# Splitting the row maxima on GpSimd in place of VectorE

## What was changed

The four operations of `shift` are issued by GpSimd, the copies as `tensor_scalar` with 1.0 and 0.0. `rowmax` has two halves used in turn, so that VectorE's first maximum of a unit waits for the split of two units ago. The order of GpSimd names `place` and `parts` with other lags and `shift` between them.

```diff
 AT_DVE_ORDER = stages(
-    "shift-- bias max0- max1- max2- max3- max4- outputs--- max5- max6- result--- max7- ")
+    "bias max0- max1- max2- max3- max4- outputs--- max5- max6- result--- max7- ")
 AT_POOL_ORDER = stages(
-    "place--- parts-- ")
+    "place- shift-- parts ")
...
-             "shift_parted": ("dve", 1), "pv_done": ("pe", 4), "o_taken": ("dve", 1), "vals_done": ("dve", 1)}
+             "shift_parted": ("pool", 1), "pv_done": ("pe", 4), "o_taken": ("dve", 1), "vals_done": ("dve", 1)}
...
-        rowmax = sb("at_rowmax", [P, 2, 8])
+        rowmax = sb("at_rowmax", [P, 2, 2, 8])
...
+                elif kind == "shift":
+
+                    wait(pool, "max_read", g, 7)
+                    wait(pool, "shift_filled", g - 1)
+                    passed(pool)
+                    rows = rowmax[:, par % 2]
+                    shift_link(copy(mpart[:, :, 0, :], rows), g, 1)
+                    shift_link(nc.gpsimd.tensor_tensor(mrest[:, :, :], rows, mpart[:, :, 0, :], ALU.subtract), g, 2)
+                    passed(pool)
+                    shift_link(copy(mpart[:, :, 1, :], mrest[:, :, :]), g, 3)
+                    nc.gpsimd.tensor_tensor(mpart[:, :, 2, :], mrest[:, :, :], mpart[:, :, 1, :],
+                                            ALU.subtract).then_inc(S["shift_parted"], 1)
...
-                        wait(dve, "shift_parted", g - 1)
-                    nc.vector.reduce_max(rowmax[:, :, n], slot("max", n)[:, :, :], AX.X).then_inc(S["max_read"], 1)
-                elif kind == "shift":
-
-                    wait(dve, "max_read", g, 7)
-                    wait(dve, "shift_filled", g - 1)
-                    link(nc.vector.tensor_copy(mpart[:, :, 0, :], rowmax[:, :, :]))
-                    link(nc.vector.tensor_tensor(mrest[:, :, :], rowmax[:, :, :], mpart[:, :, 0, :], ALU.subtract))
-                    link(nc.vector.tensor_copy(mpart[:, :, 1, :], mrest[:, :, :]))
-                    nc.vector.tensor_tensor(mpart[:, :, 2, :], mrest[:, :, :], mpart[:, :, 1, :],
-                                            ALU.subtract).then_inc(S["shift_parted"], 1)
+                        wait(dve, "shift_parted", g - 2)
+                    nc.vector.reduce_max(rowmax[:, par % 2, :, n], slot("max", n)[:, :, :], AX.X).then_inc(S["max_read"], 1)
```

More of the change, by code:

```diff
@@ L407, in link, with shift_link @@
                 pool.wait_ge(S["parts_link"], g * LINKS + i)
+            def shift_link(ins, g, i):
+                ins.then_inc(S["shift_link"], 1)
+                pool.wait_ge(S["shift_link"], g * LINKS + i)
             def stage(kind, n, g, par, before):
@@ L440, in _ @@
             dve.wait_ge(S["cleared"], 2 + 2 * DEEP)
-            LINKS = {"shift": 3, "outputs": 1}
+            LINKS = {"outputs": 1}
             def stage(kind, n, g, par, before):
```

## The computation

```python
qkv = x @ Wqkv.T + bqkv
q, k, v = jnp.split(qkv.reshape(B, H, S, 3 * hd), 3, axis=-1)
scores = jnp.einsum('bhsd,bhtd->bhst', q, k) * (1.0 / math.sqrt(hd))
attn = jax.nn.softmax(scores, axis=-1)
vals = jnp.einsum('bhst,bhtd->bhsd', attn, v).reshape(B, S, D)
return vals @ Wo.T + bo
```

## Where the time went without the edit

| | |
|---|---|
| median of 3 runs | 3597.51 us (3596.64 to 3598.01) |
| profiled execution, its own time | 3596.61 us |
| span of its trace | 3594.8 us |
| 300 to 400 us of the trace: PE, DVE, ACT, POOL busy | 95.36, 95.17, 81.93, 34.85 us |
| granted TensorE clock there | 1.00 of full speed |
| distance of the same instruction in two units (L568 at 310.65 and 323.20) | 12.54 us |

### Profiler output for the unedited kernel

One profiled execution on the slowest core, in us unless ns is written; L12 is line 12 of the kernel. 1 busy time (PEld: TensorE's weight loads), 2 busy tenths in 40 slices (PEclk: granted clock), 3 DMA queues, 4 the chain that ended last, 5 costly groups with the idle time before them and its releaser, 6 DMA issues. The chain is left out here.

```text
span 3594.8 us, 150765 instructions
## 1 busy us (share of the span) xinstructions
PE 3418.6 (95%) x64800; PEld 1945.6 (54%) x64800; DVE 3173.1 (88%) x3696; ACT 2346.6 (65%) x3217; POOL 1507.8 (42%) x924
## 2 busy tenths in 40 slices
PE   5999969999999999999999999999999999999997
PEld 2333335555555555555555555555555555555554
DVE  6999958889899898899889899898998989999894
ACT  3888746665766667666676666767666676666764
POOL 3333234344444444444444444444444434444441
PEclk7999979999999999999999999999999999999999
DMA  2000011111111111111111111111111111111112
GB/s 73 2 1 1 1 44 38 32 42 31 35 52 37 42 31 43 36 48 39 31 47 32 36 51 32 47 31 37 52 37 39 31 47 32 47 39 32 47 31 68
DMA packets 59837, 132.38 MB, mean 37 GB/s; under 512 B 10420, under 2 KB 33464, under 8 KB 59320
## 3 DMA queue, kind: packets, MB, share of 16 engines
q1 hardware_dynamic: 59320, 124.04, 11.9%
HBM read 23.58 MB, written 4.19 MB: 8 GB/s over the span
## 5 line engine op out<-in xcount | busy, mean ns | idle before, releaser
L1103 PE MATMUL slot<-w_qkv,xs 128*128 (+1 forms) x2304 | 1096.9, 606 | 34.4 <-ACT xs L955 30.5
L832 POOL TENSOR_TENSOR cosq<-cosq,sinq 128x1024 f32<-128x1024 f32 x384 | 904.7, 2368 | 442.1 <-DVE sinq L872 436.3
L827 POOL TENSOR_TENSOR half_sq<-sq 128x1024 f32<-128x1024 f32 x192 | 453.9, 2364 | 1302.3 <-ACT sq L963 1290.4
L1103 PEld LDWEIGHTS slot<-w_qkv,xs 128*128 128x128 f32 x2304 | 405.3, 191 | 410.8 <-issue 397.2
L870 DVE TENSOR_TENSOR cosq<-slot,table 128x1024 f32<-128x1024 f32 x384 | 468.5, 1220 | 67.2 <-ACT sq L963 60.7
L963 ACT ACTIVATE sq<-slot 128x1024 f32<-128x1024 f32 x384 | 393.5, 1025 | 193.9 <-PE slot L1103 193.7
L872 DVE TENSOR_TENSOR sinq<-slot,table 128x1024 f32<-128x1024 f32 x384 | 466.5, 1215 | 0.0
L898 DVE TENSOR_TENSOR qk<-cosq,ry 128x1024 f32<-128x1024 f32 x384 | 459.4, 1218 | 1.3 <-POOL cosq L832 1.3
L1052 PE MATMUL slot<-ident,qk 128*128 128x128 f32 x3072 | 399.4, 276 | 33.4 <-issue 16.3
L1052 PEld LDWEIGHTS slot<-ident,qk 128*128 128x128 f32 x3072 | 350.1, 142 | 149.4 <-issue 82.3
L1126 PE MATMUL slot<-oT,w_o 128*128 128x512 f32 x768 | 342.4, 599 | 2.4 <-DVE oT L923 2.4
(11 more groups left out here) (120 smaller groups left out, 4684.0 us busy)
## 6 DMA issues: line engine op xcount, KB each, us to landing
vb<-va SPq DMA_DIRECT2D x192, 390.0 KB, 3.5
vb<-va SPq DMA_DIRECT2D x144, 130.0 KB, 3.7
w_qkv<-in_w_qkv SPq DMA_DIRECT2D x56, 192.0 KB, 3.0
w_o<-in_w_o SPq DMA_DIRECT2D x6, 512.0 KB, 5.0
w<-in_w SPq DMA_DIRECT2D x6, 342.0 KB, 5.0
res<-in_x SPq DMA_DIRECT2D x4, 512.0 KB, 6.1
out<-w_qkv SPq DMA_DIRECT2D x8, 256.0 KB, 3.1
kept<-res SPq DMA_DIRECT2D x1, 1536.0 KB, 8.4
```

Of the source, the lines that this page charges most:

```text
L827: nc.gpsimd.tensor_tensor(half_sq[:, :, :], squares[:, :, 0, :], squares[:, :, 1, :], ALU.add).then_inc(S["folded"], 1)
L832: nc.gpsimd.tensor_tensor(cosq[:, side], cosq[:, side], sinq[:, side], ALU.add).then_inc(S["qk"[side] + "_added"], 1)
L1103: last = nc.tensor.matmul(slot(kind, n)[:, i, :], xs[:, n * P:(n + 1) * P], w_qkv[:, unit // BATCH % 2, "qkv".index(kind), i * SEQ:(i + 1) ...
```

## Measured

The kernel needs nearly the same time, 0.28% less.

| | before | after |
|---|---|---|
| median | 3597.51 us (3593.5 to 3602.16, 9 runs) | 3588.48 us (3583.04 to 3594.42, 9 runs) |
| ratio | | 0.9972, 95% interval 0.9962 to 0.9982 |
| profiled execution, its own time | 3596.61 us | 3585.78 us |
| span of its trace | 3594.8 us | 3584.0 us |
| one unit, mean of the 27 between the third and the thirtieth transposition of the maxima | 12.572 us | 12.278 us |

The kernel is 0.28% faster. The gain lies in global attention: of the 10.8 us by which the spans differ, 9.65 us lie between the first and the last transposition of the maxima (58.63 to 449.19 us before, 58.57 to 439.48 us after). The 27 units in the middle account for 7.9 us of them, 84.32 to 423.76 us before and 84.13 to 415.63 us after.

The account below looks back on a forecast made before the run. VectorE, busy 95% of global attention, looked like the bound, but four PSUM slots tie the units together. A gain of 31 x 0.27 = 8.4 us gave likeliest 3589 us, between 3580 and 3598.

Parts of the forecast that it names:

- What bounds the stage: Global attention: VectorE, busy 95%, looks like the bound, but four PSUM slots tie the units and engine order matters as much.
- How much of the 0.83 us can be cashed in: Unit start: bias addition 0.50 us earlier, third maxima matmul 0.22 instead of 0.49 us behind the scores matmul; 0.27 us a unit.
- A reading that was wrong: After the third maxima matmul: TensorE's chain and ScalarE's exponentials follow each other with no other wait of VectorE's.
- GpSimd's price: Split on GpSimd: four operations at most 301 ns each, ending at 310.65 at worst, likelier 310.2; transposition hardly late.
- The condition named for the slower outcome: GpSimd operations at 0.4 us or more make transposition and DMA 0.4 us late every unit: 3608 us; slower: 0.12.
- a part of the gain lost at the DMA of the shift rows: First scores matmul: weights released by this DMA before 314.38; if it lands close to that, 0.27 us shrinks towards zero.
- The sum: Global attention, units of 12.54 us repeated 32 times: 31 x 0.27 = 8.4 us gained, likeliest 3589 us.

## Looking back

### Why the prediction was right

The prediction was 3589 us, in a range of 3580 to 3598; the measured median is 3588.48 us. The mechanism that it named is the one that the runs show. That the two times agree within 1 us is in part luck: single runs of one kernel scatter by some 10 us, and the sum behind the prediction is made up a little differently from what was measured. Point by point:

- **What bounds the stage.** The prediction held that VectorE, busy 95% of it, is not a plain bound, because the engines are tied by four PSUM slots. That is shown. With two of the split operations put back on VectorE it is busy 95.28 us in a hundred and not 92.50, and the unit stays at 12.28 us. With a single buffer of maxima and the same operations as the changed kernel it is busy only 89.92 us in a hundred, the unit is 12.69 us and the kernel 3605.28 us.
- **How much of the 0.83 us can be cashed in.** It said that the bias addition waits for the projection, so that the first maximum comes only about half a microsecond earlier, and that the third maxima matmul then closes up from 0.49 to 0.22 us behind the scores matmul, 0.27 us a unit. Measured: 0.45 us earlier, a distance of 0.22 us, and 0.27 us in three units of four. It let the bias addition start 0.03 us after the projection's last matmul; it starts 0.08 us after it (303.68 to 303.76), which cost nothing, as the first maximum has some 0.18 us of slack now. **This is the main cause of the outcome: VectorE's first maximum of a unit, which frees the PSUM slot that the third maxima matmul waits for, starts 0.94 us after the last maximum ended and no longer 1.39 us (1.48 us in every fourth unit), which shortens the units from 12.55 us (12.63 us) to 12.28 us, 7.9 us over the 27 units in the middle.** With one operation in place of the split on VectorE, and nothing else of the change, it starts 0.95 us after it and the unit is 12.28 us as well. The remaining part of VectorE's 0.83 us was off the path and became waiting.
- **A reading that was wrong.** It said that behind the third maxima matmul nothing in the unit waits for VectorE any more. The trace of the kernel before shows two such waits: the weight load at 320.10 waits 0.26 us for a row maximum that ended at 320.05, and the transposition of the values at 317.63 waits 0.33 us for VectorE. The misreading changed nothing in the outcome: from the third maxima matmul to the next transposition of the maxima it took 11.67 us before and 11.66 us after, so these waits did not shrink with VectorE's work.
- **GpSimd's price.** It bounded a small operation by 301 ns and expected the split to end about 1.3 us after the last maximum, before the transposition needs it. Measured: 204 and 218 ns and 1.42 us, with 0.36 us to the transposition. That this costs nothing is shown by the kernel before with a single operation in place of the split and nothing given to GpSimd: 12.28 us a unit too. The condition named for the slower outcome, a split so late that it holds up the transposition, is real: with two more small copies ahead of it the transposition came 0.52 us later and the unit grew to 12.77 us.
- **The step that missed: a part of the gain lost at the DMA of the shift rows.** The prediction called that likely, without putting it into its 3589 us. Nothing was lost. The scores matmul behind the DMA started 3.12 us after the end of the copy that feeds it before (311.26 to 314.38) and 2.84 us after it now (305.76 to 308.60), where the products matmuls ahead of it end. That the weight load names the DMA as its last release, in a wait of 0.84 us, does not say that the DMA landed at the end of the wait. The DMA engines moved nothing more after 313.6 us in the kernel before and after 308.1 us in the changed one, so the transfer was over about 0.8 and 0.5 us ahead of the weight load (314.38 and 308.59); when its semaphore arrived is not shown.
- **The sum.** 31 x 0.27 = 8.4 us was forecast; the medians differ by 9.0 us, the spans of the two traces by 10.8 us, of which 9.65 us lie in global attention. The forecast took all units before as 12.54 us and missed that every fourth lasts 12.63 us; the mean gain is 0.294 us in the 27 middle units, and 1.7 us more came from the first and the last ones, which it did not treat apart.

On moving work between the two engines, the Trainium skill, page "Perfetto Trace Analysis", section "Optimizing Scalar/DVE Operations", warns that GpSimd and VectorE share an SBUF read port, so that offloading between them "might not help". No such interference is seen in this trace: VectorE's bias addition, which now runs beside the split, takes 425 ns, against 424 ns before the change with GpSimd idle, and the first row maximum beside it takes 1.22 us, like the others. Both read PSUM, so the case is a mild one for that rule. The Trainium skill, page "GPSIMD Engine Reference", section "Engine selection", puts GpSimd at about half VectorE's speed for two-input elementwise work. With 16 elements a partition the ratio is smaller here, 218 against 176 ns. Most of the 218 ns does not depend on the size: the same operation on 256 elements takes 670 ns, from which some 190 ns of fixed time can be estimated.

### What to carry to other kernels

On an engine that is busy 95% of a stage, ask first which of its results another engine waits for, and how far that wait can close before the next one holds: here 0.83 us removed was worth 0.27 us in most units, and both could be read from the timeline before. When a chain of small dependent operations moves to a slower engine, give the buffer that it reads a second copy: without it the same move cost 0.24% instead of gaining 0.28%. And a bracket that names a DMA as the last release does not tell when in the wait it landed; the DMA traffic of the stretch tells more.

### What the runs showed of the hardware

A dependent pair on GpSimd has a gap of 0.09 us when a `tensor_tensor` follows a copy, and of 0.19 us when a copy of the split follows the operation that it depends on; on VectorE the gap is about 0.03 us. Four dependent operations of 16 elements thus take 1.21 us on GpSimd (303.57 to 304.78) against 0.80 us on VectorE. In this program each copy with a wait ahead of it on GpSimd also has a semaphore increment issued ahead of it, so the 0.19 us may be the price of that instruction; no run separates the two.

The windowed stack, identical in all kernels but for its start, took between 3140.8 us (one operation on VectorE) and 3152.9 us (one buffer) from the last transposition of the maxima to the end of the span. That scatter of the rest of the program is larger than the gain, and its cause is not shown; it is why the unit's length and not the total was compared.
